# Four message-passing layers on one core: waits of the VectorE sums moved onto the adds, ScalarE's order in the first layer changed, gathers given other waits

## The chip, the cores and the metric

The kernel runs on one core of a Trainium2 chip. The metric is the device time of one execution in microseconds (us). The kernel before took 6296.3 us, the median of three runs (6295.16, 6296.30, 6305.07). A further execution was profiled; it took 6302.94 us.

## The reference, cut to what matters

A graph of 6250 nodes and 106250 edges, sorted by receiver, goes through four layers. Each computes messages from the rows of the senders and sums them at the receivers; each adds its result to the node features `x` (256 floats a node). All of it is in float32.

```
h = relu(layernorm(x))
# layer 0: a tensor product, its weights from a network of 4 layers on edge_attr_16
up  = h @ W_up;  tpw = silu(silu(silu(rbf @ M1) @ M2) @ M3) @ M4
m0  = tpw[0]*x0*sh0 + tpw[3]*<x1, sh1>/sqrt(3);   m1 = tpw[1]*x0*sh1 + tpw[2]*x1*sh0
msg = segment_sum(m, receiver);  linear maps, a polynomial, linear maps, batch norm;  x += ...
# layer 1: mean over the senders' rows
x += relu(batchnorm(segment_sum((h @ W_src)[src], dst) / max(deg, 1) + h))
# layers 2 and 3: attention with 8 heads of 32
alpha = leaky_relu(a_src[src] + a_dst[dst] (+ a_edge));  p = exp(alpha - segment_max)
out = segment_sum(xp[src] * p) / segment_sum(p);  x += layernorm(...)
```

## The kernel before, in words

The edges are cut into 880 steps of 128 (831 of edges, up to 49 more where a step must not cross a tile of 128 nodes). One step of a message-passing stage always does the same: GpSimd gathers the 128 senders' rows from HBM into SBUF with one indirect DMA; ScalarE, VectorE and TensorE turn them into messages; TensorE multiplies a 128x128 one-hot matrix (`sel`, the edge's place in its node tile) with the messages, which sums them by receiver into PSUM; VectorE adds that PSUM tile to `k.acc`, the accumulator of all 49 node tiles in SBUF, at a tile number that it reads into a register. The kernel has no scheduler: each engine's list of instructions is written out by hand, loops hold two or three batches a turn, and semaphores tie the engines together. An engine runs its list in order, so a wait holds all that stands behind it.

**First layer, `convolve` (tag c0), lines 997 to 1315.** Batches of 8 steps, 110 of them, each in two halves `m` of 4 steps. `t` is the batch. GpSimd (lines 1085 to 1100) gathers `rows`, two buffers of a batch; a half may be overwritten when `S["x"]` says that VectorE has read it (L1279). ScalarE has one list, `body` (L1150): `stage(q, t)` (L1113) takes the output of layer q of the radial network out of PSUM (`psM`), q = 0 to 3, for batches ahead of the current one; `spread` (L1125) makes `z`, the rows times the edge's spherical components, 12 activations a half; `scale` (L1134) scales the one-hots by the first component into `selk`, 4 activations; `rbf_load` (L1057) sends off a DMA on ScalarE's queue. TensorE: `last_layer` (L1199) gives the weights of a half in `psT` and signals `S["tp"]`; `multiply` (L1211, L1214) sums a half; `layer` (L1185, L1188) and `turn` (L1177) are the radial network. Its order in batch t: `last_layer(t+1, 0)`, `multiply(t, 0)`, layer 3 of t+2, layer 1 of t+3, `last_layer(t+1, 1)`, `multiply(t, 1)`, layer 2 of t+3, `turn(t+4)`. VectorE: `products` of a half (L1273 to L1283; the last signals `S["msg"]`, for which `last_layer` and the next `spread` of that half wait), `add` (L1300) and `select` (L1259), the one-hots of a batch. The order in batch t: `products(t,0)`, `add(t-1,1)`, `select(t+1)`, `products(t,1)`, `add(t,0)`.

**Second layer, `aggregate` (tag g1).** Batches of 8 steps, 110 of them. GpSimd gathers at L864, TensorE sums at L890 and L893, VectorE adds at L985 and L988.

**Attention, `gat` (tags g2 and g3).** Batches of 16 steps, 55 of them in each of two layers. Three row buffers. In batch t, VectorE does `score` (L2000 to L2004), the one-hots `oneT` (L1991), the maxima `within` (L2013 to L2024), then the four quarters of the adds of batch t-1, `add(t-1, at, q)` (L2084, L2087, 4 adds each), between them `between`, `differ`, and at the end `rescale` (L2093) and `weigh` (L2068, the messages of batch t, two halves of 8 steps). TensorE: `sums` of quarter 0 (L1871, L1874), `turn` (L1882), quarter 1, `edges_of` (L1888), quarter 2, `columns` (L1893), quarter 3, `spread` of the next batch (a load of 16 registers, L1851, then L1857), `factors` (L1902), `back` (L1909). PSUM holds two quarters of sums. GpSimd gathers batch t+1 at L1842; the dictionary `behind` gives it, in front of some gathers of a batch, a wait for a semaphore that TensorE signals: `dt` (`back`), `zt` (`turn`), `tb` (`edges_of`), `cc` (`columns`).

At every add, `v.wait_ge(S["acc"], ...)` stands in front of the expressions that compute the accumulator's address. In the profile the register work of the address carries the wait, and the add follows it.

Of the kernel before, what the change touches and what calls it, by code (L numbers as in the profile page):

```python
# [9 lines left out]
ALU = mybir.AluOpType  # L10
# [27 lines left out]
U = 16  # L38
# [99 lines left out]
def later(i):  # L138

    return not isinstance(i, int) or i > 0  # L140


def reach(eng, sem, value):
# [633 lines left out]
def aggregate(nc, k, tag, w_e, att_edge):  # L777
# [8 lines left out]
    with es:  # L786
# [168 lines left out]
        def _(v):  # L955
# [14 lines left out]
            def add(t, c, i, left):  # L970
                _, at = nc.values_load_multi_w_load_instructions(
                    k.node_tile[0:1, ds(t * U2, U2)], engines=[DVE], min_val=0, max_val=NT - 1,
                    skip_runtime_bounds_check_because="made in prepare() from counts of at most NT - 1")
                for half in range(2):
                    v.wait_ge(S["hb" if half else "ha"], t + 1)
                    of = psA[:, half]
                    for n in range(Q):
                        u = half * Q + n
                        if u == 0 and isinstance(t, int) and t == 0:
                            v.wait_ge(S["cl"], 5)  # L980
                        else:
                            v.wait_ge(S["acc"], t * U2 + u)
                        to = wide(k.acc[:, ds(at[u], 1), :])
                        if n == 3:
                            nc.vector.tensor_tensor(to, to, of[:, 2, 0:W], ALU.add).then_inc(S["acc"], 1)  # L985
                        else:
                            to = to.rearrange("p (o d) -> p o d", o=2)
                            nc.vector.tensor_tensor(to, to, of[:, 0:2, n * HALF:(n + 1) * HALF], ALU.add  # L988
                                                    ).then_inc(S["acc"], 1)

            eras(v, add)
            v.wait_ge(S["acc"], ST)
# [4 lines left out]
def convolve(nc, k, tag):  # L997
# [8 lines left out]
    with es:  # L1006
# [77 lines left out]
        @block.gpsimd  # L1084
        def _(g):
            for w in (m1, m2, m3):
                g.memset(w[:], 0.0).then_inc(S["wf"], 1)

            def gather(t, b, i):
                g.wait_ge(i_sem[b], i * 16 + 16)  # L1090
                for m in range(2):
                    if later(i):
                        g.wait_ge(S["x"], t * 2 + (m - 3))
                    g.sem_inc(S["go"], 1)
                    for n in range(4):
                        g.indirect_dma_start(rows[b][:, m, place(n), :], None, k.table,  # L1096
                                             bass.IndirectOffsetOnAxis(ap=idx[b][:, 4 * m + n:4 * m + n + 1], axis=0)
                                             ).then_inc(g_sem[b][m], 16)

            pairs(g, NBC, gather)  # L1100

        @block.scalar
        def _(a):
# [44 lines left out]
            scale(0, 0, 0, 0)  # L1148

            def body(t, b, i):  # L1150
                if is_one(t + 3):
                    stage(0, t + 3, 1 - b)
                    if is_one(t + 5):
                        rbf_load(a, t + 5, 1 - b)
                if is_one(t + 2):
                    stage(2, t + 2, b)
                spread(t, b, i, 1)
                scale(t, b, i, 1)
                if is_one(t + 2):
                    stage(3, t + 2, b)  # L1160
                if is_one(t + 3):
                    stage(1, t + 3, 1 - b)
                if is_one(t + 1):
                    spread(t + 1, 1 - b, i + b, 0)
                    scale(t + 1, 1 - b, i + b, 0)

            batches(a, body)
# [82 lines left out]
        def _(v):  # L1250
# [39 lines left out]
            def add(t, m, at):  # L1290

                for q in range(2):
                    v.wait_ge(S["mm"], t * 4 + (2 * m + q + 1))
                    for u in range(2):
                        if isinstance(t, int) and t + m + q + u == 0:
                            v.wait_ge(S["cl"], 1)
                        else:
                            v.wait_ge(S["acc"], t * UC + (4 * m + 2 * q + u))
                        to = wide(k.acc[:, ds(at[2 * q + u], 1), 0:D])
                        nc.vector.tensor_tensor(to, to, psA[:, q, u, :], ALU.add).then_inc(S["acc"], 1)  # L1300

            select(0, 0, 0)

# [434 lines left out]
def gat(nc, k, tag, edge, own):  # L1738
# [13 lines left out]
    with es:  # L1752
# [81 lines left out]
        def _(g):  # L1834
            def gather(t, b, i):
                g.wait_ge(ix[b], i * 16 + 16)
                behind = {0: S["dt"], 5: S["zt"], 7: S["tb"], 11: S["cc"]}
                for u in range(U):
                    if u in behind:
                        reach(g, behind[u], t)  # L1840
# [141 lines left out]
        def _(v):  # L1982
# [89 lines left out]
            def add(t, at, q):  # L2072
# [2 lines left out]
                of = psA[:, q % 2]  # L2075
                for n in range(Q):
                    u = q * Q + n
                    if u:
                        v.wait_ge(S["acc"], t * U + u)
                    else:  # L2080
                        v.wait_ge(S["rs"], t + 1)
                    to = wide(k.acc[:, ds(at[u], 1), :])
                    if n == 3:
                        nc.vector.tensor_tensor(to, to, of[:, 2, 0:RW], ALU.add).then_inc(S["acc"], 1)  # L2084
                    else:
                        to = to.rearrange("p (o d) -> p o d", o=2)
                        nc.vector.tensor_tensor(to, to, of[:, 0:2, n * HALF:(n + 1) * HALF], ALU.add).then_inc(S["acc"], 1)  # L2087

            def rescale(t, at):
                v.wait_ge(S["w"], t + 1)  # L2090
# [334 lines left out]
```

## Time and profile before

| | us |
|---|---|
| profiled execution, own time | 6302.94 |
| its span, first to last instruction | 6300.2 |
| PE (TensorE) busy | 4311.6 (68%) |
| DVE (VectorE) busy | 3984.9 (63%) |
| POOL (GpSimd) busy | 3481.8 (55%) |
| ACT (ScalarE) busy | 3123.6 (50%) |
| mean granted clock of TensorE | 0.836 of 2.4 GHz |

The first layer's loop lies at about 190 to 1765 us, the second's at 2030 to 3141, the attention loops at 3300 to 4630 and 4823 to 6168. A row of a timeline has the start, the time covered, the engine, the line, the operation, the tiles it writes and reads, how many instructions were merged (x3) and, in brackets, how long the engine had been idle and what ended it. "issue" is idle time for which the profile shows no cause. The granted clock is a share of 2.4 GHz; 0.5 is 1.2 GHz.

### The profile page before, as it was taken

The page shows a single profiled execution, that of the slowest core. Times are in us where ns is not written, and L with a number is a line of the kernel's source. Part 1 is how long each engine was busy: PE and PEld are TensorE (multiplying, and loading weights), DVE is VectorE, ACT ScalarE, POOL GpSimd, SP SyncE. Part 2 cuts the span into 40 slices and gives each one's busy share as a digit, 9 for nine tenths or more (in the row PEclk, how much of TensorE's full clock was granted, in tenths as well). Part 3 has the DMA queues.
Part 4 walks back from the last instruction along what each step waited for, and adds up shares of the span by engine and source line. Part 5 has one row for each costly group of instructions (what it writes and reads, how often), then busy time and mean ns, then how long its engine had stood idle before and what let it go on. Part 6 is the DMA issues. An engine that isn't in the chain of part 4 may idle for free. (4 is left out here: it accounts for less than half of the span.)

```text
span 6300.2 us, 93667 instructions
## 1 busy us (share of the span) xinstructions
PE 4311.6 (68%) x22227; PEld 3319.1 (53%) x22228; DVE 3984.9 (63%) x8362; ACT 3123.6 (50%) x8998; POOL 3481.8 (55%) x3592
## 2 busy tenths in 40 slices
PE   4788888888866666666565565665575656666666
PEld 2566666666655555555454454554533545555542
DVE  4577777777755333333376777767775767777777
ACT  3688888788835444444353333333343333333332
POOL 2456556556500777777606666666602666666650
PEclk8999999999978888888887777777787777777777
DMA  7333333333312555555424444444403444444432
GB/s 242 93 80 81 80 80 82 80 79 81 79 48 63 135 135 135 135 134 135 111 96 133 120 122 123 120 122 123 120 11 103 121 115 121 115 119 116 119 106 85
DMA packets 677756, 676.61 MB, mean 107 GB/s; under 512 B 457143, under 2 KB 546136, under 8 KB 675852
## 3 DMA queue, kind: packets, MB, share of 16 engines
q0 software_dynamic: 173552, 491.76, 27.7%
q1 hardware_dynamic: 363791, 153.85, 9.6%
q10 hardware_dynamic: 140316, 29.88, 2.3%
q8 instruction: 41, 0.67, 0.0%
q14 instruction: 56, 0.45, 0.0%
HBM read 616.96 MB, written 57.70 MB: 107 GB/s over the span
## 5 line engine op out<-in xcount | busy, mean ns | idle before, releaser
L1096 POOL DMA_INDIRECT c0rows<-rows,c0idx x880 | 930.8, 1058 | 626.9 <-DVE c0prod L1279 371.6
L1842 POOL DMA_INDIRECT g3rows<-sender_rows,g3idx x880 | 834.9, 949 | 711.3 <-issue 246.2
L1842 POOL DMA_INDIRECT g2rows<-sender_rows,g2idx x880 | 837.0, 951 | 573.3 <-issue 245.4
L864 POOL DMA_INDIRECT g1rows<-rows,g1idx x880 | 832.9, 946 | 558.2 <-DMA g1idx<-src_of 290.3
L1125 ACT ACTIVATE c0z<-c0rows,c0sh 128x128 f32<-128x128 f32 x2640 | 792.3, 389 | 0.0
L1874 PE MATMUL g3psA<-g3rows,g3sel 128*128 128x136 f32 x2640 | 459.9, 337 | 416.5 <-DVE g3rows L2068 289.7
L1874 PE MATMUL g2psA<-g2rows,g2sel 128*128 128x132 f32 x2640 | 446.2, 332 | 415.3 <-DVE g2rows L2068 287.9
L988 DVE TENSOR_TENSOR acc<-acc,g1psA 128x258 f32 x660 | 279.7, 424 | 698.3 <-PE g1psA L890 519.3
L893 PE MATMUL g1psA<-g1rows,g1sel 128*128 128x129 f32 x2640 | 470.9, 346 | 360.4 <-DMA g1rows<-rows,g1idx 320.0
L1874 PEld LDWEIGHTS g3psA<-g3rows,g3sel 128*128 128x128 f32 x2640 | 419.5, 238 | 467.3 <-issue 311.0
L893 PEld LDWEIGHTS g1psA<-g1rows,g1sel 128*128 128x128 f32 x2640 | 451.8, 257 | 404.0 <-issue 336.8
L1874 PEld LDWEIGHTS g2psA<-g2rows,g2sel 128*128 128x128 f32 x2640 | 407.3, 237 | 459.5 <-issue 304.3
L1211 PE MATMUL c0psA<-c0prod,c0selk 128*128 128x256 f32 x1760 | 561.8, 402 | 2.8 <-DVE acc L1300 1.5
L1214 PE MATMUL c0psA<-c0prod,c0sel 128*128 128x256 f32 x1760 | 538.8, 389 | 0.0
L2087 DVE TENSOR_TENSOR acc<-acc,g3psA 128x272 f32 x660 | 286.6, 434 | 286.8 <-PE g3psT L1909 218.2
L2087 DVE TENSOR_TENSOR acc<-acc,g2psA 128x264 f32 x660 | 281.3, 426 | 292.4 <-PE g2psT L1909 223.9
L1300 DVE TENSOR_TENSOR acc<-acc,c0psA 128x256 f32 x880 | 367.2, 417 | 97.2 <-DVE acc L1300 2.5
L1211 PEld LDWEIGHTS c0psA<-c0prod,c0selk 128*128 128x128 f32 x1760 | 326.0, 195 | 114.5 <-issue 41.1
L1199 PE MATMUL c0psT<-c0m,c0r 64*128 64x256 f32 x1760 | 250.0, 403 | 188.2 <-DVE c0prod L1283 188.2
L1214 PEld LDWEIGHTS c0psA<-c0prod,c0sel 128*128 128x128 f32 x1760 | 344.1, 196 | 49.7
L918 ACT ACTIVATE g1fT<-g1psF 128x512 f32<-128x512 f32 x104 | 62.1, 597 | 573.4 <-PE g1psA L890 573.4
L1113 ACT ACTIVATE c0r<-c0psM 128x512 f32<-128x512 f32 x330 | 197.2, 598 | 254.3 <-PE c0psM L1188 184.3
(439 smaller groups left out, 9033.4 us busy)
## 6 DMA issues: line engine op xcount, KB each, us to landing
g2bc<-dst_rows SPq DMA_DIRECT2D x55, 512.0 KB
g3bc<-dst_rows SPq DMA_DIRECT2D x55, 512.0 KB, 3.7
g1f<-in_edge_attr SPq DMA_DIRECT2D x103, 256.0 KB, 3.5
c0rows<-rows,c0idx POOLq DMA_INDIRECT x880, 2.7
g1rows<-rows,g1idx POOLq DMA_INDIRECT x880
g2rows<-sender_rows,g2idx POOLq DMA_INDIRECT x880
g3rows<-sender_rows,g3idx POOLq DMA_INDIRECT x880, 2.8
rbf_steps<-prep_extra POOLq DMA_DIRECT2D x7, 1024.0 KB, 9.1
```

Of the source, the lines that this page charges most:

```text
L864: g.indirect_dma_start(rows[b][:, u, 0:D], None, k.table, bass.IndirectOffsetOnAxis(ap=idx[b][:, u:u + 1], axis=0)).then_inc(r_sem[b], 16)
L893: ins = nc.tensor.matmul(to[:, o, n * HALF:(n + 1) * HALF], sel[b][:, u, :], rows[b][:, u, o * HALF:(o + 1) * HALF], start=True, stop=True)
L988: nc.vector.tensor_tensor(to, to, of[:, 0:2, n * HALF:(n + 1) * HALF], ALU.add).then_inc(S["acc"], 1)
L1096: g.indirect_dma_start(rows[b][:, m, place(n), :], None, k.table, bass.IndirectOffsetOnAxis(ap=idx[b][:, 4 * m + n:4 * m + n + 1], axis=0) ...
L1125: ins = nc.scalar.activation(z[:, m, place(n), 1 + x:5 + x:3, :], row[:, 0:2 + x:1 + x, :], ACT.Copy, scale=sh[b][:, 4 * m + n, 1 + x:2 + x])
L1199: ins = nc.tensor.matmul(psT[:, m, u, q, :], r3[b][half, (2 * m + q) * P:(2 * m + q + 1) * P], m4[half, :], start=True, stop=True)
L1211: nc.tensor.matmul(out, selk[:, m, n, :], prod[:, m, 0, place(n), :, :].rearrange("p k c -> p (k c)"), start=True, stop=False)
L1214: ins = nc.tensor.matmul(out, sel[b][:, 4 * m + n, :], prod[:, m, 1, place(n), :, :].rearrange("p k c -> p (k c)"), start=False, stop=True)
L1300: nc.vector.tensor_tensor(to, to, psA[:, q, u, :], ALU.add).then_inc(S["acc"], 1)
L1842: g.indirect_dma_start(rows[b][:, u, 0:TW], None, k.sender_rows, bass.IndirectOffsetOnAxis(ap=idx[b][:, u:u + 1], axis=0)).then_inc(gas[b] ...
L1874: ins = nc.tensor.matmul(to[:, o, n * HALF:(n + 1) * HALF], sel[:, u, :], rows[b][:, u, o * HALF:(o + 1) * HALF], start=True, stop=True)
L2087: nc.vector.tensor_tensor(to, to, of[:, 0:2, n * HALF:(n + 1) * HALF], ALU.add).then_inc(S["acc"], 1)
```

## The change

`known` puts a semaphore's value into a register. In the three stages' sums the wait for the preceding add is no longer an instruction ahead of the address, but sits on the add itself. In the first layer, ScalarE's `spread(t, 1)` comes ahead of stages 0 and 2, and `spread(t+1, 0)` ahead of stages 3 and 1; a gather of half m also waits for `S["tp"]`, that is for `last_layer` of the batch before and the same half. In attention, the wait for `cc` moves from ahead of the twelfth gather to ahead of the tenth, which deals the 16 gathers 5, 2, 2, 7 in place of 5, 2, 4, 5.

```diff
@@ -138,6 +138,11 @@
 def later(i):
 
     return not isinstance(i, int) or i > 0
+
+
+def known(eng, value):
+
+    return value if isinstance(value, int) else eng.lower_val(value)
 
 
 def reach(eng, sem, value):
@@ -976,17 +981,18 @@
                     of = psA[:, half]
                     for n in range(Q):
                         u = half * Q + n
-                        if u == 0 and isinstance(t, int) and t == 0:
-                            v.wait_ge(S["cl"], 5)
-                        else:
-                            v.wait_ge(S["acc"], t * U2 + u)
+                        ready = known(v, t * U2 + u)
                         to = wide(k.acc[:, ds(at[u], 1), :])
                         if n == 3:
-                            nc.vector.tensor_tensor(to, to, of[:, 2, 0:W], ALU.add).then_inc(S["acc"], 1)
+                            ins = nc.vector.tensor_tensor(to, to, of[:, 2, 0:W], ALU.add)
                         else:
                             to = to.rearrange("p (o d) -> p o d", o=2)
-                            nc.vector.tensor_tensor(to, to, of[:, 0:2, n * HALF:(n + 1) * HALF], ALU.add
-                                                    ).then_inc(S["acc"], 1)
+                            ins = nc.vector.tensor_tensor(to, to, of[:, 0:2, n * HALF:(n + 1) * HALF], ALU.add)
+                        if u == 0 and isinstance(t, int) and t == 0:
+                            ins._wait_ge(S["cl"], 5)
+                        else:
+                            ins._wait_ge(S["acc"], ready)
+                        ins.then_inc(S["acc"], 1)
 
             eras(v, add)
             v.wait_ge(S["acc"], ST)
@@ -1091,6 +1097,7 @@
                 for m in range(2):
                     if later(i):
                         g.wait_ge(S["x"], t * 2 + (m - 3))
+                        g.wait_ge(S["tp"], t * 2 + (m - 1))
                     g.sem_inc(S["go"], 1)
                     for n in range(4):
                         g.indirect_dma_start(rows[b][:, m, place(n), :], None, k.table,
@@ -1148,20 +1155,21 @@
             scale(0, 0, 0, 0)
 
             def body(t, b, i):
+                spread(t, b, i, 1)
+                if is_one(t + 2):
+                    stage(2, t + 2, b)
                 if is_one(t + 3):
                     stage(0, t + 3, 1 - b)
                     if is_one(t + 5):
                         rbf_load(a, t + 5, 1 - b)
-                if is_one(t + 2):
-                    stage(2, t + 2, b)
-                spread(t, b, i, 1)
                 scale(t, b, i, 1)
+                if is_one(t + 1):
+                    spread(t + 1, 1 - b, i + b, 0)
                 if is_one(t + 2):
                     stage(3, t + 2, b)
                 if is_one(t + 3):
                     stage(1, t + 3, 1 - b)
                 if is_one(t + 1):
-                    spread(t + 1, 1 - b, i + b, 0)
                     scale(t + 1, 1 - b, i + b, 0)
 
             batches(a, body)
@@ -1292,12 +1300,14 @@
                 for q in range(2):
                     v.wait_ge(S["mm"], t * 4 + (2 * m + q + 1))
                     for u in range(2):
+                        ready = known(v, t * UC + (4 * m + 2 * q + u))
+                        to = wide(k.acc[:, ds(at[2 * q + u], 1), 0:D])
+                        ins = nc.vector.tensor_tensor(to, to, psA[:, q, u, :], ALU.add)
                         if isinstance(t, int) and t + m + q + u == 0:
-                            v.wait_ge(S["cl"], 1)
+                            ins._wait_ge(S["cl"], 1)
                         else:
-                            v.wait_ge(S["acc"], t * UC + (4 * m + 2 * q + u))
-                        to = wide(k.acc[:, ds(at[2 * q + u], 1), 0:D])
-                        nc.vector.tensor_tensor(to, to, psA[:, q, u, :], ALU.add).then_inc(S["acc"], 1)
+                            ins._wait_ge(S["acc"], ready)
+                        ins.then_inc(S["acc"], 1)
 
             select(0, 0, 0)
 
@@ -1834,7 +1844,7 @@
         def _(g):
             def gather(t, b, i):
                 g.wait_ge(ix[b], i * 16 + 16)
-                behind = {0: S["dt"], 5: S["zt"], 7: S["tb"], 11: S["cc"]}
+                behind = {0: S["dt"], 5: S["zt"], 7: S["tb"], 9: S["cc"]}
                 for u in range(U):
                     if u in behind:
                         reach(g, behind[u], t)
@@ -2075,16 +2085,18 @@
                 of = psA[:, q % 2]
                 for n in range(Q):
                     u = q * Q + n
-                    if u:
-                        v.wait_ge(S["acc"], t * U + u)
-                    else:
-                        v.wait_ge(S["rs"], t + 1)
+                    ready = known(v, t * U + u if u else t + 1)
                     to = wide(k.acc[:, ds(at[u], 1), :])
                     if n == 3:
-                        nc.vector.tensor_tensor(to, to, of[:, 2, 0:RW], ALU.add).then_inc(S["acc"], 1)
+                        ins = nc.vector.tensor_tensor(to, to, of[:, 2, 0:RW], ALU.add)
                     else:
                         to = to.rearrange("p (o d) -> p o d", o=2)
-                        nc.vector.tensor_tensor(to, to, of[:, 0:2, n * HALF:(n + 1) * HALF], ALU.add).then_inc(S["acc"], 1)
+                        ins = nc.vector.tensor_tensor(to, to, of[:, 0:2, n * HALF:(n + 1) * HALF], ALU.add)
+                    if u:
+                        ins._wait_ge(S["acc"], ready)
+                    else:
+                        ins._wait_ge(S["rs"], ready)
+                    ins.then_inc(S["acc"], 1)
 
             def rescale(t, at):
                 v.wait_ge(S["w"], t + 1)
```

## Rows read from the trace of the kernel before

**Rows 1.** Windows of the first layer: each engine's busy time, granted clock, DMA share, GB/s.

```profile
240.00:1740.00 1500.00, 1321.07 (x6454) 997.03 (x6454) 1124.59 (x2227) 1207.47 (x3815) 898.77 (x848) 0.98 0.34 80
...
1006.00:1009.00 3.00, 3.00 (x14) 2.30 (x15) 2.54 (x5) 3.00 (x11) 2.39 (x3) 0.74 0.39 95
```

**Rows 2.** Single lines: count, ns minimum/median/maximum, first and last start in us, forms.

```profile
L1259 DVE TENSOR_TENSOR c0sel<-iota,dst_in x110: 1210/1216/1221, 194.1 to 1743.9; 128x1024 f32<-128x1024 f32 x110
...
L864 POOL DMA_INDIRECT g1rows<-rows,g1idx x880: 942/947/1057, 2029.7 to 3129.5; - x176
...
L2093 DVE SCALAR_TENSOR_TENSOR acc<-g2psT,acc x54: 431/432/434, 3360.4 to 4604.8; 128x264 f32 x54
```

**Rows 3.** Timeline of TensorE, one usual batch of the first layer.

```profile
1035.37 1.13 PE L1199 MATMUL c0psT<-c0m,c0r 64*128 64x256 f32 x8 [1.69 <-DVE c0prod L1283]
...
1039.99 1.02 PE L1188 MATMUL c0psM<-c0r,c0m 128*128 128x512 f32 x2
...
1047.33 0.27 PE L1177 MATMUL c0psM<-ident,c0rbf 128*128 128x128 f32 x1
```

**Rows 4.** Timeline of VectorE, the same batch.

```profile
1032.16 0.42 DVE L1273 TENSOR_TENSOR c0z<-c0z 128x256 f32<-128x256 f32 x1 [2.42 <-ACT c0z L1125]
...
1033.17 0.95 DVE L1279 TENSOR_TENSOR c0prod<-c0psT,c0rows 128x768 f32<-128x768 f32 x1
...
1041.72 2.10 DVE L1300 TENSOR_TENSOR acc<-acc,c0psA 128x256 f32 x4
...
1046.07 0.42 DVE L1273 TENSOR_TENSOR c0z<-c0z 128x256 f32<-128x256 f32 x1 [2.25 <-ACT c0z L1125]
```

**Rows 5.** Timeline of ScalarE, the same batch.

```profile
1035.02 3.60 ACT L1125 ACTIVATE c0z<-c0rows,c0sh 128x128 f32<-128x128 f32 x12
...
1038.52 1.26 ACT L1134 ACTIVATE c0selk<-c0sel,c0sh 128x128 f32<-128x128 f32 x4
...
1041.13 0.60 ACT L1113 ACTIVATE c0r<-c0psM 128x512 f32<-128x512 f32 x1 [1.34 <-PE c0psM L1188]
...
1042.43 3.60 ACT L1125 ACTIVATE c0z<-c0rows,c0sh 128x128 f32<-128x128 f32 x12
```

**Rows 6.** Timeline of GpSimd, the same batch.

```profile
1034.91 0.94 POOL L1096 DMA_INDIRECT c0rows<-rows,c0idx  x1 [2.89 <-DVE c0prod L1279]
...
1037.40 1.88 POOL L1096 DMA_INDIRECT c0rows<-rows,c0idx  x1 [0.30 <-issue]
```

**Rows 7.** DMA issues of the page: count, us from issue to landing.

```profile
c0rows<-rows,c0idx POOLq DMA_INDIRECT x880, 2.7
```

**Rows 8.** Timeline of VectorE, one batch of the first attention layer.

```profile
3909.06 0.29 DVE L2018 SCALAR_TENSOR_TENSOR g2sc<-g2zz 128x128 f32<-128x128 f32 x1
...
3909.39 0.43 DVE L2021 TENSOR_TENSOR_SCAN g2fwd<-g2ln,g2sc 128x128 f32<-128x128 bf16 x1
...
3915.30 0.43 DVE L2084 TENSOR_TENSOR acc<-acc,g2psA 128x264 f32 x1
...
3923.55 1.57 DVE L2087 TENSOR_TENSOR acc<-acc,g2psA 128x264 f32 x3 [4.79 <-PE g2psT L1909]
```

**Rows 9.** Timeline of TensorE, the same batch.

```profile
3904.43 3.00 PE L1874 MATMUL g2psA<-g2rows,g2sel 128*128 128x132 f32 x12 [5.29 <-DVE g2rows L2068]
...
3914.36 0.60 PE L1893 MATMUL g2psT<-ones,g2inc 1*128 1x1 f32 x4
...
3915.78 1.62 PE L1874 MATMUL g2psA<-g2rows,g2sel 128*128 128x132 f32 x12 [0.82 <-DVE acc L2084]
...
3920.12 2.09 PE L1857 MATMUL g2psE<-recv,g2oneT 128*128 x16 [2.28 <-issue]
...
3922.84 0.47 PE L1909 MATMUL g2psT<-ident,g2df 128*128 128x128 f32 x1
```

**Rows 10.** Timeline of GpSimd, the same batch.

```profile
3909.32 0.94 POOL L1842 DMA_INDIRECT g2rows<-sender_rows,g2idx  x1 [3.44 <-PE g2psT L1882]
...
3914.33 0.95 POOL L1842 DMA_INDIRECT g2rows<-sender_rows,g2idx  x1 [0.30 <-issue]
```

## The prediction, made before the changed kernel was run

> **What bounds the kernel now.** I read the windows by stage first, then single lines for their period, then one batch of each stage engine by engine. No engine is busy over the whole span; the program is four message-passing stages, each with its own limit.
>
> The first layer is a loop of 110 batches. From its first to its last `select` it takes 1743.9 - 194.1 = 1549.8 us, 14.2 us a batch [rows 2], with TensorE at a granted clock of 0.98 and busy 88% of the stretch [rows 1]. In a usual batch TensorE works without a break from 1035.37 to 1047.33 + 0.27 = 1047.60, that is 12.23 us, and then waits: 1.69 us of idle stand before each round, ended by VectorE's last product [rows 3]. VectorE has itself waited, 2.42 and 2.25 us, for ScalarE's `z` [rows 4]. ScalarE wrote `z` late because it stood 1.34 us at a stage of the radial network that needs TensorE's third layer (start 1039.99), then did another stage, and only then began `spread` at 1042.43 [rows 3, 5]. That closes a ring: TensorE's products and third layer, ScalarE's stages, `spread`, VectorE's products, TensorE. It has the length of the batch, 1046.07 - 1032.16 = 13.91 us [rows 4]. The mean of 14.2 is above it through the filling at the start and through a spell of lower granted clock (0.74 over three us at 1006 [rows 1]) that makes about one batch in seven longer by some 1.7 us (0.25 of mean times seven).
>
> The aggregation stage is GpSimd's: 880 gathers start over 3129.5 - 2029.7 = 1099.8 us, 1.25 us each, 8 a batch, without a hole [rows 2]. Nothing in the change shortens that queue, so I count nothing for it.
>
> The two attention layers take (4604.8 - 3360.4)/53 = 23.5 us a batch of 16 steps [rows 2]. A chain runs through them. After its adds 4 to 7, VectorE frees a PSUM half (3915.30 + 0.43 = 3915.73); TensorE's last sums, which had stood 0.82 us for it, start at 3915.78; behind them come a register load and the spread matmuls (3920.12), the factors and `back` (3922.84 + 0.47); VectorE, idle 4.79 us, then does adds 12 to 15 (3923.55), the rescale, the products and again `score` [rows 8, 9].
>
> **The change, part by part.**
>
> *Waits at the sums.* In a chain of adds each waits for the one before. Three of them cover 1.57 us at 0.43 each [rows 8]: a pitch of (1.57 - 0.43)/2 = 0.57, so 0.14 us between end and start. The wait sits on the register instruction that computes the address, and the add can only follow it. Two dependent operations whose wait is on the second one itself stand closer: 3909.06 + 0.29 = 3909.35 to 3909.39, 0.04 us [rows 8]. The change computes both registers first and puts the wait on the add, so each chained add should win 0.14 - 0.04 = 0.10 us (0.11 before rounding of the rows). Bounds: 0 if the register work does not run ahead, up to 0.14 if the hole goes entirely, and a loss of some 0.06 if the extra register value is not covered by the add of 0.43 us ahead of it. I take 0.11, as the neighbour row is the same engine, the same kind of semaphore and the same batch.
>
> What is on the path: of the four groups of adds in a batch, group 0 releases the third sums, group 1 the last sums, group 3 stands ahead of the rescale; group 2 lies in VectorE's 4.79 us hole and counts nothing. Three gaps in each of three groups, 9 x 0.11 = 1.0 us a batch. TensorE's 0.82 us of standing between third and last sums shrinks to 0.5, so it is not yet late [rows 9]. With 53 intervals and a tail a layer, both layers give 2 x 53 x 1.0 = 106, less a little for `score`, which on half of its way waits for TensorE at half clock (twelve matmuls in 3.00 us at 3904.43, against 1.62 at 3915.78 [rows 9]): 104 us. In the first layer VectorE gains 6 x 0.11 = 0.7 us a batch, but it is not what bounds; in the aggregation 0. Both are hidden, behind TensorE and behind the gathers.
>
> The Trainium skill (VectorE: DVE Perf Modes, "The DRAIN you can't avoid") says that a semaphore after every operation costs nothing beyond the pipeline flush, as eight copies took the same time with and without. By it the hole would be the flush, moving a wait would win nothing, and this term would be 0; the two gaps in rows 8, 0.14 and 0.04 us behind operations of one engine, speak against that reading here, since the flush would be in both.
>
> *First layer: `spread` ahead of the exits.* `spread(t,1)` moves ahead of stages 0 and 2 and of the load of `rbf` on ScalarE's queue, `spread(t+1,0)` ahead of stages 3 and 1. So `spread(t+1,0)` no longer stands behind TensorE's third layer: it can start after `scale(t,1)`, at 1038.52 + 1.26 = 1039.78 in place of 1042.43, and would end before VectorE is through its adds (1041.72 + 2.10 = 1043.82) [rows 4, 5]. The ring opens. What bounds then is the longest queue:
> - TensorE: 12.23 us a batch [rows 3];
> - ScalarE: two spreads at 3.5 (1035.02 to 1038.52), two scales of 1.26, three stages near 0.55, a short one with the load's issue near 0.7: 11.8 [rows 5];
> - VectorE: 13.91 less the idle of 2.25: 11.7, less 0.7 by the waits: 11.0 [rows 4];
> - GpSimd: 8 x 1.25 and one gather stretched to 1.88: 10.9 [rows 6].
>
> TensorE is late next. What it needs from the moved steps: stage 2 now comes behind a spread of 3.5 us, and the third layer waits for it 4.6 us into TensorE's round (1039.99 - 1035.37). Stage 0 can start when `turn` has ended, at 0.2 in the round; stage 2 ends 1.2 later, at 1.4: 3 us to spare. ScalarE then does scale to 2.7, spread to 6.2, stages 3 and 1 (third layer over at 5.6) to 7.3, scale to 8.5, the next spread to 12.1, and meets the end of `turn` at 12.2. The load of `rbf` goes out by up to 3.5 us later, for a use two batches on. I take 12.35: 12.23 and 0.1 for handovers. Floor: 12.23; ceiling: ScalarE's 11.8 with its four waits exposed at 0.3 each, 13.0.
>
> Of the 109 intervals I count 106 as steady: 106 x (13.91 - 12.35) = 165 us. The spells come by time, one in about 99 us (seven batches of 14.2), so 13 in place of 15: 2 x 1.7 = 3 us more. Gain 168 us (bounds 106 x 0.91 = 96, and 106 x 1.68 + 3 = 181).
>
> *Gathers behind TensorE's output.* Each half of a gather batch gets a second wait, for `last_layer` of the batch before. Behind it in GpSimd's queue are its four gathers and all later ones; who waits for those is `spread`. The release moves from L1279's end (1034.12, gather at 1034.91, so 0.79 from release to start) to the end of `last_layer`, 2.4 us later for half 0 and about 4 for half 1, that one standing behind multiply and two network layers [rows 3, 4, 6]. Start to landed is then 3 x 1.25 + 0.9 + 2.7 = 7.4 us [rows 6, 7]: 1.9 + 7.4 = 9.3 into the round, for a spread one whole round further, at 12.3 + 2.7 = 15. Cover 5.7 us for half 0; for half 1, 8.4 + 7.4 = 15.8 against 20.8. Cost 0; if the cover were gone, each us would count 108 times.
>
> *Five, two, two, seven.* The tenth gather of an attention batch, at 3914.33 [rows 10], now waits for the column matmuls (3914.36 + 0.60 [rows 9]) and 0.79 of release, 3915.75: 1.4 late. Seven gathers of 1.25 end at 3924.5, against `back` at 3923.3: the next batch's first five go up to 0.7 late and are caught up by the 3.44 us that GpSimd idles before its sixth [rows 10]. The last of the seven starts at 3923.25 and has landed 2.7 later, at 3926.0 (the first layer's time to landing [rows 7]); who waits for it is the next `score`, which stands behind VectorE's products, and these end after TensorE's first sums have begun, 5.29 us after `back` at 3928.6 [rows 9]: a cover of 2.6 us or more. Cost 0; where `back` comes earlier the cover is thinner, so I keep +20 us as the upper bound.
>
> **The sum.** 168 + 104 = 272 us. The profiled execution took 6302.9 (span 6300.2), 6.6 above the median 6296.3, within the spread of the runs shown (6295 to 6305): 6031 from the one, 6024 from the other. I take 6022, nearer to the median, with which the result will be compared.
>
> **Rivals.**
> - *The ring opens but ScalarE holds* (its waits exposed, or `stage 2` late for the third layer): a batch of 12.7 to 13.2. For it: ScalarE at 11.8 is only 0.4 below TensorE. Against: its waits end early in the layout above. Gain 75 to 128 there, time 6064 to 6117. Chance 0.16.
> - *The moved waits win nothing*: the register work is exposed, or the hole belongs to the adds themselves (the rule cited would have it so). Only the first layer gains, 168 us: 6128. Against: the 0.04 us gap. Chance 0.06.
> - *TensorE's clock turns better*: shorter holes in attention (5.29 us before the first sums [rows 9]) keep more of a batch at 2.4 GHz in place of 1.2; first sums at full speed would take 1.4 us less. One batch in three gaining it, 36 of 106: 50 us more, 5972 or below. Chance 0.1.
> - *TensorE's clock turns worse*, ending slower than before: in attention the last sums and the spread, 3915.78 to 3922.8, run at full clock now; if half-clock stretches fell on them and on the third sums, 5.7 us of matmuls would double. That beats the gain of 272 from 2.6 us a batch on, in 106 batches. At 3 us: 6342. For it: the stretches move with the batch. Against: they follow TensorE's holes, which keep their place. Chance 0.03.
> - *The change doesn't do what it says*: the order leaves the ring closed by something I don't see, and holds 13.9: only the 104 stay, 6192. Chance 0.04.
> The forecast itself, 5985 to 6060, has 0.61.
>
> **How the numbers follow.** 5975 to 6115 takes in the forecast, ScalarE's rival, and leaves out 0.07 below and about 0.13 above. A change of 0.2% (12.6 us) is what can be told from none. Slower 0.04, the clock's 0.03 and 0.01 for a stall that I don't see; same 0.01, if gains and such a stall cancel; faster 0.95.
>
> **What would show it.** Right: three chained adds cover about 1.35 us in place of 1.57; TensorE's idle before L1199 falls from 1.69 to near 0 and VectorE's `z` waits go; `select` to `select` 12.3 us; attention batches 1.0 us shorter; 880 aggregation gathers over 1100 us as before. Wrong: waits of ScalarE for gathered rows, or of TensorE's L1188 for ScalarE; a first-layer pitch above 13; a granted clock in attention off from before.

## The result and the profile after

The changed kernel takes 5969.35 us (median of 8 runs, 5966.46 to 5977.35) against 6298.65 us of the kernel before (8 runs beside it, 6295.16 to 6305.48): ratio 0.9477, interval 0.9466 to 0.9487, 329 us less. The forecast was 6022 us in a range of 5975 to 6115. The direction, the ring of the first layer and the waits at the sums came out as argued. What brings the spells (short stretches in which TensorE's granted clock is at the lower of its two levels) didn't, nor did the length of TensorE's round, and the time lies 5.7 us below the range. Its profiled execution took 5969.85 us, with a span of 5968.1.

Single lines of the kernel after, as in [rows 2] (count, ns minimum/median/maximum, first and last start):

```profile
L1267 DVE TENSOR_TENSOR c0sel<-iota,dst_in x110: 1207/1216/1219, 192.0 to 1522.2; 128x1024 f32<-128x1024 f32 x110
...
L869 POOL DMA_INDIRECT g1rows<-rows,g1idx x880: 942/947/1011, 1809.2 to 2908.9; - x176
...
L2105 DVE SCALAR_TENSOR_TENSOR acc<-g2psT,acc x54: 431/432/434, 3138.3 to 4324.8; 128x264 f32 x54
L2105 DVE SCALAR_TENSOR_TENSOR acc<-g3psT,acc x54: 431/432/434, 4605.9 to 5821.2; 128x264 f32 x54
```

The kernel before, the rescale of attention layer 3, beside [rows 2]:

```profile
L2093 DVE SCALAR_TENSOR_TENSOR acc<-g3psT,acc x54: 431/432/434, 4884.0 to 6152.2; 128x264 f32 x54
```

By these lines the 332.1 us between the two spans (6300.2 and 5968.1) fall so:

| stretch, first to last start | before | after | difference | forecast |
|---|---|---|---|---|
| first layer, `select` | 1549.8 | 1330.2 | -219.6 | -168 |
| aggregation, 880 gathers | 1099.8 | 1099.7 | -0.1 | 0 |
| attention layer 2, rescale | 1244.4 | 1186.5 | -57.9 | -52 |
| attention layer 3, rescale | 1268.2 | 1215.3 | -52.9 | -52 |
| all else | | | -1.6 | 0 |

Nearly all that was missed, 51.6 of 60 us, lies in the first layer.

Windows of the kernel after: the first layer and the two attention loops (the stretch, its length, busy time of PE, PEld, DVE, ACT and POOL with their counts, granted clock, DMA share, GB/s):

```profile
240.00:1500.00 1260.00, 1260.00 (x6331) 958.24 (x6330) 1097.02 (x2178) 1179.37 (x3735) 812.96 (x830) 1.00 0.40 93
3140.00:4320.00 1180.00, 754.59 (x4419) 630.67 (x4420) 870.77 (x1843) 460.57 (x1368) 795.71 (x831) 0.76 0.45 126
4640.00:5820.00 1180.00, 776.19 (x4372) 649.98 (x4371) 865.89 (x1853) 458.82 (x1386) 773.13 (x809) 0.73 0.44 120
```

The two attention loops of the kernel before, stretches of the same length:

```profile
3380.00:4560.00 1180.00, 713.61 (x4207) 594.11 (x4207) 830.46 (x1752) 438.98 (x1304) 761.99 (x802) 0.77 0.44 122
4900.00:6080.00 1180.00, 722.34 (x4189) 598.32 (x4187) 832.81 (x1767) 439.73 (x1323) 745.66 (x787) 0.77 0.43 118
```

TensorE is busy 1260 of 1260 us: it is the bound of the first layer now, with a granted clock of 1.00 where [rows 1] had 0.98. ScalarE is busy 94% of the stretch, so it runs close behind.

Timeline of TensorE of the kernel after, one batch of the first layer:

```profile
1000.88 1.14 PE L1207 MATMUL c0psT<-c0m,c0r 64*128 64x256 f32 x8
...
1005.50 1.02 PE L1196 MATMUL c0psM<-c0r,c0m 128*128 128x512 f32 x2
...
1012.82 0.27 PE L1185 MATMUL c0psM<-ident,c0rbf 128*128 128x128 f32 x1
1013.02 0.92 PE L1207 MATMUL c0psT<-c0m,c0r 64*128 64x256 f32 x6
```

No row of it carries idle time; the 1.69 us of [rows 3] are gone. From the first row to the last it is 1013.02 - 1000.88 = 12.14 us. The next round starts 0.20 us after the start of `turn` (L1185), before its 0.27 us are over.

Timeline of VectorE of the kernel after, the same batch:

```profile
1000.14 0.88 DVE L1305 TENSOR_TENSOR acc<-acc,c0psA 128x256 f32 x2 [0.85 <-PE c0psA L1222]
1000.93 1.22 DVE L1267 TENSOR_TENSOR c0sel<-iota,dst_in 128x1024 f32<-128x1024 f32 x1
1002.07 0.42 DVE L1281 TENSOR_TENSOR c0z<-c0z 128x256 f32<-128x256 f32 x1
...
1005.13 1.77 DVE L1305 TENSOR_TENSOR acc<-acc,c0psA 128x256 f32 x4
...
1012.28 0.87 DVE L1305 TENSOR_TENSOR acc<-acc,c0psA 128x256 f32 x2 [0.83 <-PE c0psA L1222]
1013.08 1.22 DVE L1267 TENSOR_TENSOR c0sel<-iota,dst_in 128x1024 f32<-128x1024 f32 x1
```

The waits for `z` of [rows 4] are gone: L1281 follows without idle. VectorE now waits at its adds, for TensorE's sums. Four chained adds cover 1.77 us where [rows 4] had 2.10, which is 0.11 a gap.

Timeline of ScalarE of the kernel after, the same batch:

```profile
1002.75 3.60 ACT L1132 ACTIVATE c0z<-c0rows,c0sh 128x128 f32<-128x128 f32 x12
1006.56 0.60 ACT L1120 ACTIVATE c0r<-c0psM 128x512 f32<-128x512 f32 x1 [0.20 <-PE c0psM L1196]
...
1009.11 3.60 ACT L1132 ACTIVATE c0z<-c0rows,c0sh 128x128 f32<-128x128 f32 x12
```

The stage that had stood 1.34 us in [rows 5] stands 0.20 us, behind a `spread` in place of ahead of it.

Timeline of VectorE of the kernel after, one attention batch:

```profile
3688.49 1.35 DVE L2094 TENSOR_TENSOR acc<-acc,g2psA 128x264 f32 x3
3689.88 0.43 DVE L2091 TENSOR_TENSOR acc<-acc,g2psA 128x264 f32 x1
...
3698.34 1.36 DVE L2094 TENSOR_TENSOR acc<-acc,g2psA 128x264 f32 x3 [5.32 <-PE g2psT L1919]
```

Timeline of TensorE of the kernel after, the same batch:

```profile
3679.79 3.00 PE L1884 MATMUL g2psA<-g2rows,g2sel 128*128 128x132 f32 x12 [4.96 <-DVE g2rows L2078]
...
3690.37 1.62 PE L1884 MATMUL g2psA<-g2rows,g2sel 128*128 128x132 f32 x12 [0.39 <-DVE acc L2091]
...
3694.71 2.12 PE L1867 MATMUL g2psE<-recv,g2oneT 128*128 x16 [2.28 <-issue]
```

Timeline of GpSimd of the kernel after, the same batch:

```profile
3684.67 0.94 POOL L1852 DMA_INDIRECT g2rows<-sender_rows,g2idx  x1 [2.09 <-PE g2psT L1892]
...
3690.77 1.01 POOL L1852 DMA_INDIRECT g2rows<-sender_rows,g2idx  x1 [1.40 <-PE g2psT L1903]
...
3698.34 0.95 POOL L1852 DMA_INDIRECT g2rows<-sender_rows,g2idx  x1 [0.30 <-PE g2psT L1919]
```

Three chained adds cover 1.35 us where [rows 8] had 1.57. TensorE's idle ahead of the last sums fell from 0.82 to 0.39, so TensorE still waits there. The tenth gather now stands 1.40 us, and the wait ahead of the sixth is 2.09 in place of 3.44 [rows 10]: the delay moved and added nothing. The first sums take 3.00 us as in [rows 9].

### The profile page after: what moved, and what is told of

Read it like the earlier page. It is cut to its first block and busy times, and to the rows that moved or that the text cites. A ratio compares the mean times of both kernels' runs of the same rounds, so it can differ in the third digit from the quotient of the medians.

```text
span 5968.1 us, 90473 instructions
## 1 busy us (share of the span) xinstructions
PE 4307.7 (72%) x22227; PEld 3333.1 (56%) x22228; DVE 3974.1 (67%) x8362; ACT 3119.8 (52%) x8998; POOL 3424.8 (57%) x3592
## 5 line engine op out<-in xcount | busy, mean ns | idle before, releaser
L1103 POOL DMA_INDIRECT c0rows<-rows,c0idx x880 | 862.2, 980 | 481.3 <-issue 342.9
L1884 PE MATMUL g3psA<-g3rows,g3sel 128*128 128x136 f32 x2640 | 474.6, 344 | 341.6 <-DVE g3rows L2078 268.4
L1884 PEld LDWEIGHTS g3psA<-g3rows,g3sel 128*128 128x128 f32 x2640 | 435.7, 247 | 394.5 <-issue 293.3
L1219 PE MATMUL c0psA<-c0prod,c0selk 128*128 128x256 f32 x1760 | 546.8, 392 | 1.9 <-DVE acc L1305 1.9
L1222 PE MATMUL c0psA<-c0prod,c0sel 128*128 128x256 f32 x1760 | 523.7, 379 | 0.0
L1141 ACT ACTIVATE c0selk<-c0sel,c0sh 128x128 f32<-128x128 f32 x880 | 279.7, 390 | 3.4 <-PE c0psA L1222 0.2
L938 ACT ACTIVATE g1sel<-iota,dst_in 128x128 f32<-128x128 f32 x880 | 267.7, 389 | 7.1 <-PEq L78 5.3
```

Of the source, the lines that this page charges most:

```text
L1141: ins = nc.scalar.activation(selk[:, m, n, :], sel[b][:, 4 * m + n, :], ACT.Copy, scale=sh[b][:, 4 * m + n, 0:1])
L1219: nc.tensor.matmul(out, selk[:, m, n, :], prod[:, m, 0, place(n), :, :].rearrange("p k c -> p (k c)"), start=True, stop=False)
L1222: ins = nc.tensor.matmul(out, sel[b][:, 4 * m + n, :], prod[:, m, 1, place(n), :, :].rearrange("p k c -> p (k c)"), start=False, stop=True)
L1884: ins = nc.tensor.matmul(to[:, o, n * HALF:(n + 1) * HALF], sel[:, u, :], rows[b][:, u, o * HALF:(o + 1) * HALF], start=True, stop=True)
```

## The experiments

Ratios are to the kernel before. "After" is 5969 us.

**The waits alone** (the kernel before with the change's hunks at the three `add` only, in each of them as here):

```diff
-                    if u:
-                        v.wait_ge(S["acc"], t * U + u)
...
+                    ready = known(v, t * U + u if u else t + 1)
...
+                        ins._wait_ge(S["acc"], ready)
```

> The kernel before with only the waits at the sums moved (all three stages), ScalarE's order and the gathers' waits as before. Theory: chained adds go from a pitch of 0.57 to 0.46 us, attention batches get 1.0 to 1.1 us shorter in 106 intervals, the first layer and the aggregation stay: 6298.65 less 106 to 117, so 6182 to 6193. Rival, the waits win nothing: 6298. Rival, they carry part of the first layer's gain too: below 6170.

Measured: 6187.88 us beside 6301.56, ratio 0.9819 (0.9802 to 0.9835), 114 us less. The first layer keeps its time: `select` runs from 191.1 to 1740.4, 1549.3 us. The gain is attention's alone: its two layers fall by 57.4 and 52.6 us.

**ScalarE's order alone** (before, with the hunk in `body`):

```diff
             def body(t, b, i):
+                spread(t, b, i, 1)
+                if is_one(t + 2):
+                    stage(2, t + 2, b)
...
                 scale(t, b, i, 1)
+                if is_one(t + 1):
+                    spread(t + 1, 1 - b, i + b, 0)
```

> The kernel before with only ScalarE's order in the first layer changed. Theory (TensorE's round of 12.14 us bounds, and the spells of half clock come from TensorE's holes, so they go with the holes): the first layer's select-to-select mean falls from 14.2 to 12.2 us, no spell of half clock in it, 6298.65 less 215 to 225, so 6074 to 6084. Rival (spells come by time): 13 spells stay, 6298.65 less 190, 6105 to 6110. Rival (the order needs the faster adds or the gathers' new wait): pitch above 12.6, time above 6130.

Measured: 6084.49 us, ratio 0.965 (0.9634 to 0.9666), 217 us less. Its single line of `select` and its window of the first layer:

```profile
L1260 DVE TENSOR_TENSOR c0sel<-iota,dst_in x110: 1212/1216/1219, 190.7 to 1522.1; 128x1024 f32<-128x1024 f32 x110
```

```profile
240.00:1500.00 1260.00, 1260.00 (x6331) 958.34 (x6330) 1092.89 (x2179) 1179.26 (x3735) 838.28 (x832) 1.00 0.42 93
```

1331.4 us, within about 1 us of the whole change: the order alone brings all of the first layer's gain, with VectorE's adds and GpSimd's queue as they were.

**The gathers' edits alone** (before, with both new waits of GpSimd):

```diff
+                        g.wait_ge(S["tp"], t * 2 + (m - 1))
...
-                behind = {0: S["dt"], 5: S["zt"], 7: S["tb"], 11: S["cc"]}
+                behind = {0: S["dt"], 5: S["zt"], 7: S["tb"], 9: S["cc"]}
```

> The kernel before with only the gathers' waits changed (last_layer's signal in the first layer, tenth in place of twelfth gather in attention). Theory: hidden, within 4 us of 6298.65. Rival: the tenth gather's wait makes attention faster or slower by 0.1 us a batch, 10 us; rival: the late gathers hold spread, over 6310.

Measured: 6299.72 us, ratio 0.9996 (0.9986 to 1.0005). Nothing. The three parts add up: 114 + 217 + 2 = 333 against 329.

**The gathers' edits taken out of the changed kernel**, one at a time. First the wait for `tp`:

```diff
-                        g.wait_ge(S["tp"], t * 2 + (m - 1))
```

> The changed kernel without the gathers' new wait for last_layer in the first layer. Theory (gathers have microseconds of cover either way): within 4 us of 5969. Rival (the wait keeps gathers off VectorE's select and so is worth something): 5975 to 5990.

Then the gathers dealt 5, 2, 4, 5 again:

```diff
-                behind = {0: S["dt"], 5: S["zt"], 7: S["tb"], 9: S["cc"]}
+                behind = {0: S["dt"], 5: S["zt"], 7: S["tb"], 11: S["cc"]}
```

> The changed kernel, with attention's gathers dealt 5, 2, 4, 5 as before. Theory (gathers have cover, the wait's place counts for nothing): within 5 us of 5969. Rival (the later release of seven gathers costs or saves a tenth of a us a batch): 10 us either way.

Measured: 5968.01 us, ratio 0.9472 (0.9455 to 0.9489), and 5965.18 us, ratio 0.9471 (0.9458 to 0.9484). Neither edit is worth anything that shows in either kernel.

**TensorE's hole filled in the kernel before.** Behind `turn` TensorE waits for ScalarE's exit of it and then does nine transposes that nobody reads:

```diff
+                if not isinstance(t, int) or t > 3:
+                    pe.wait_ge(S["rx"], t + 1)
+                    for f in range(9):
+                        nc.tensor.transpose(psM[:, b, (1 + f % 3) * P:(2 + f % 3) * P], k.ident[:, :], k.ident[:, :])
```

> The kernel before, with TensorE's hole at the end of each round of the first layer filled: after turn it waits for ScalarE's stage 0 and then does nine more 128x128 transposes into a free part of psM (about 1 us), whose results nobody uses. The round itself keeps its 13.9 us. Theory (spells of half clock come from the hole): the 15 batches of 15.6 us become 13.9, the first layer's loop 22 to 26 us shorter, 6273 to 6277, granted clock 1.0 through the loop. Rival (spells come by time): no batch changes, 6298, or above by what the filling delays.

Measured: 6274.69 us, ratio 0.9958 (0.9941 to 0.9974), 27 us less with more work. Its single line of `select` and its window:

```profile
L1263 DVE TENSOR_TENSOR c0sel<-iota,dst_in x110: 1211/1217/1219, 191.9 to 1715.3; 128x1024 f32<-128x1024 f32 x110
```

```profile
240.00:1500.00 1260.00, 1217.16 (x6347) 925.13 (x6346) 962.85 (x1905) 1033.08 (x3263) 769.55 (x727) 1.00 0.35 82
```

The ring stays at 13.9 us a batch, but the granted clock is 1.00 in place of 0.98 and the long batches are gone: 1523.4 us in place of 1549.8. The length of this stretch repeats well (1549.3 us with the waits alone, 1549.9 with the gathers' edits alone), so the 26.4 us are the filling's. The spells of the kernel before cost that much, and they don't come by time: with the hole filled and the batch as long, they are gone.

**A short hole put into the changed kernel** (TensorE waits for ScalarE's exit of `turn`, and does no extra work):

```diff
+                if not isinstance(t, int) or t > 3:
+                    pe.wait_ge(S["rx"], t + 1)
```

> The changed kernel, with one wait more on TensorE in the first layer: after turn it waits until ScalarE's stage 0 has read the result, so that a hole of 0.8 to 1 us opens in each round; no work is added. Theory (holes bring the spells of half clock): the pitch grows to about 13 us and spells of 3.4 us at 1.2 GHz come back in the loop, at least some five; 5969 plus 90 to 130, 6060 to 6100. Rival (a hole under some size brings none): granted clock stays 1.0, the pitch alone grows, 5969 plus 85 to 100.

Measured: 6095.45 us, ratio 0.967 (0.9653 to 0.9688). The waits of TensorE over 240 to 1500 us (us in total, times, longest) and the window:

```profile
PE c0psT L1209 <- ACT c0rT L1120: 104.5, 94, 1.4
```

```profile
240.00:1500.00 1260.00, 1155.52 (x5772) 875.84 (x5772) 1004.98 (x1987) 1074.83 (x3403) 720.95 (x758) 1.00 0.36 85
```

The time is in the range expected, but for another reason: there is no spell in this stretch, the clock stays at 1.00. The batch alternates between 13.0 and 13.6 us. The holes of 1.1 us (104.5 / 94) in 109 batches are 121 us, nearly the whole loss of 126. The rival had the clock right and the size too small (85 to 100). The theory that any such hole brings spells fell, so a wider hole was tried.

**A wider hole in the changed kernel** (the wait is for ScalarE's `scale`):

```diff
+                if not isinstance(t, int) or t > 3:
+                    pe.wait_ge(S["sk"], t * 2 - 4)
```

> The changed kernel, with TensorE held after turn until ScalarE's following scale is done: a hole of about 2 us in each round of the first layer, and no work added. A hole of up to 1.4 us in a round of 13.3 had brought no spell of half clock, one of 1.69 in a round of 13.9 (the kernel before) had brought 15. Theory (a large enough hole brings spells): pitch 14.2 to 14.6 us, and spells of 3.4 us at 1.2 GHz in the loop; 6195 to 6240. Rival (something else in the old order brought them, not the hole): granted clock 1.0 through the loop.

Measured: 6316.06 us, ratio 1.0027 (1.0017 to 1.0037), slower than the kernel before by 0.27% and above the range expected. TensorE's waits, and windows: the first layer, and four us without and with a spell:

```profile
PE c0psT L1209 <- ACT c0selk L1141: 194.9, 82, 2.8
```

```profile
240.00:1500.00 1260.00, 1067.42 (x4964) 803.37 (x4965) 867.28 (x1706) 924.38 (x2928) 614.61 (x650) 0.94 0.31 73
...
1036.00:1040.00 4.00, 4.00 (x25) 3.11 (x24) 3.85 (x8) 3.12 (x9) 0.70 (x1) 1.00 0.11 33
...
1048.00:1052.00 4.00, 4.00 (x14) 3.24 (x13) 0.84 (x2) 0.75 (x3) 3.09 (x4) 0.64 0.26 72
```

With 2.4 us of hole (194.9 / 82) the spells are back, 44 of them in these 1260 us. In the two short windows TensorE is busy throughout; it starts 25 matmul instructions at a clock of 1.00 and 14 at 0.64, though not of the same shapes. The mean batch is (1873.6 - 190.4)/109 = 15.44 us, 3.2 above that of the changed kernel (1330.2/109 = 12.20), of which the hole itself is 2.4.

**TensorE given more to do** (after, the third layer of the network computed twice, the second time over the first):

```diff
+                    if q == 3:
+                        nc.tensor.matmul(psM[:, b, :], m3[:, :], r2[b][:, :], start=True, stop=True)
```

> The changed kernel, with the radial network's third layer computed twice on TensorE (the same result written twice), 0.86 us of work more a round. Theory (TensorE's round bounds the first layer): pitch 12.14 to 13.0 us, 5969 plus 92 = 6061. Rival (ScalarE, at 11.8, or GpSimd bounds it): pitch grows by under 0.5 us, below 6025.

Measured: 6061.03 us, ratio 0.9618 (0.9596 to 0.964), 92 us more than after. `select` runs from 191.1 to 1616.1, 95 us longer than after and all on the path: TensorE is the bound.

**One group of adds put back in the old form**, group 1 and, in a second kernel, group 2 (the same with `q == 2`):

```diff
-                    ready = known(v, t * U + u if u else t + 1)
+                    if q == 1:
+                        v.wait_ge(S["acc"], t * U + u)
+                    ready = None if q == 1 else known(v, t * U + u if u else t + 1)
```

> The changed kernel, with the four adds of quarter 1 in attention put back to the old form (wait on the register work). Theory (quarter 1 lies on the chain to TensorE's last sums): 3 gaps x 0.11 x 106 batches = 35 us more, 6000 to 6008. Rival (the gain comes from VectorE's total, whichever adds are shorter, spread evenly over four quarters): 110/4 = 28, which q2 put back would show as well.

> The changed kernel, with the four adds of quarter 2 in attention put back to the old form. Theory (quarter 2 lies in VectorE's idle time ahead of back): no change, within 5 us of 5969. Rival (all quarters count): 28 us more.

Measured: group 1 at 5999.57 us, ratio 0.9525 (0.9512 to 0.9538), 30 us more than after; group 2 at 5965.93 us, ratio 0.9467 (0.9454 to 0.9479), nothing. So the one is on the path and the other hidden, as the prediction had it. How group 1's 30 us divide was not expected: 28 of them in layer 2 (3138.9 to 4353.6, 1214.7 us) and 4 in layer 3. Its windows of the two loops:

```profile
3140.00:4320.00 1180.00, 747.49 (x4313) 629.96 (x4314) 852.08 (x1796) 451.06 (x1336) 787.00 (x821) 0.73 0.45 124
4640.00:5820.00 1180.00, 725.86 (x4359) 596.31 (x4357) 866.46 (x1847) 458.14 (x1382) 779.23 (x820) 0.80 0.44 123
```

Against the kernel after, the clock fell in the first (0.76 to 0.73), and rose in the second (0.73 to 0.80). It would fit that TensorE's half-clock stretches fall elsewhere in a batch after a small shift, and so give or take some 0.2 us a batch against the 0.33 expected; no run tried this.

**A register load at another address.** Each fourth attention batch is some 3 us shorter in both kernels, and in each fourth the load of 16 registers is short. The rows of `node_of` lie 17 words apart; the experiment puts them 20 apart, and the table's size, its filling and VectorE's load are changed alike:

```diff
+KS = 20
...
-                    k.node_of[0:1, ds(t * K, U)], engines=[PE], min_val=0, max_val=NT - 1,
+                    k.node_of[0:1, ds(t * KS, U)], engines=[PE], min_val=0, max_val=NT - 1,
```

> The changed kernel, with the table of tile numbers of the attention batches laid out at 20 words a batch in place of 17, so that each register load starts at a multiple of 16 bytes. Theory (a register load of 3.8 us in three batches of four, 1.1 us in the fourth, goes by the address, and TensorE's load lies on attention's chain): all loads near 1.1 us on TensorE and 1.35 on VectorE, every batch near 20.4 us; 5969 less 80 x 2.9 = 232, so 5735 to 5760, less if GpSimd (16 x 1.25 = 20.0 us a batch) becomes the bound. Rival (the fourth batch is short for another reason): 5969.

Measured: 5716.14 us (5710.62 to 5717.54), ratio 0.9069 (0.9052 to 0.9086): 253 us below the changed kernel, the fastest of all that ran, and 19 us below the range expected (5735 to 5760), which rested on a gain of 232 us. The load's single line in the kernel after, and in this one:

```profile
L1861 PEldq TENSOR_LOAD <-node_of x110: 1104/3802/3827, 3090.0 to 5792.4; - x110
```

```profile
L1862 PEldq TENSOR_LOAD <-node_of x110: 1102/1108/1292, 3089.2 to 5540.7; - x110
```

The rescale's lines of this kernel:

```profile
L2106 DVE SCALAR_TENSOR_TENSOR acc<-g2psT,acc x54: 432/433/434, 3134.5 to 4202.4; 128x264 f32 x54
L2106 DVE SCALAR_TENSOR_TENSOR acc<-g3psT,acc x54: 432/433/434, 4482.9 to 5566.2; 128x264 f32 x54
```

Timeline of TensorE of this kernel, the end of a batch, and of GpSimd, two of its gathers:

```profile
3713.37 1.62 PE L1885 MATMUL g2psA<-g2rows,g2sel 128*128 128x132 f32 x12 [0.46 <-DVE acc L2092]
3714.83 0.61 PE L1882 MATMUL g2psA<-g2rows,g2sel 128*128 128x264 f32 x2
3715.27 1.83 PE L1868 MATMUL g2psE<-recv,g2oneT 128*128 x16
```

```profile
3707.87 0.98 POOL L1853 DMA_INDIRECT g2rows<-sender_rows,g2idx  x1 [0.30 <-issue]
3709.15 0.95 POOL L1853 DMA_INDIRECT g2rows<-sender_rows,g2idx  x1 [0.30 <-issue]
```

The median load fell from 3.80 to 1.11 us, and the 2.28 us of "issue" idle ahead of the `spread` matmuls are gone. GpSimd, which had stood for TensorE, now starts a gather every 1.25 us or a little later (1.28 in the rows), behind idle of no more than its usual 0.30 almost throughout. The mean batch of 16 gathers is (4202.4 - 3134.5)/53 = 20.15 us in layer 2 and (5566.2 - 4482.9)/53 = 20.44 in layer 3, that is 1.26 and 1.28 a gather. By this GpSimd has become the bound of attention as it is of the aggregation; no run gave it more or less to do.

## Why the prediction was off, point by point

1. *A ring bounds the first layer, and the new order opens it.* Right. The order alone brought 217 us, and both of its marks, TensorE's 1.69 us and VectorE's waits for `z`, went.
2. *TensorE is late next.* Right: it is busy 1260 of 1260 us, and work added there came out in the time. **The size of its round was wrong.** I had measured 12.23 to the end of `turn` and put 0.1 of handovers on it. The round is 12.14: the successor starts 0.20 us after `turn`'s start and not 0.27, and nothing is handed over on an engine that never waits. (12.35 - 12.14) x 106 = 22 us.
3. *"The spells come by time, one in about 99 us", so that 3 us were to be gained.* **This step failed.** Filling TensorE's hole, with the batch left at 13.9 us, took the spells away and 26.4 us with them; in the changed kernel there is neither a hole nor a spell from 240 to 1500 us. That is 23 us more than the forecast had. The last 6 us of the first layer's 51.6 are what is left, the three of 109 batches at its start and end for which the forecast had no gain. The bounds failed as well: their top, a gain of 181 us in the first layer, rested on the same 12.23 and the same spells, and 219.6 were measured. With 104 in attention that top gives some 6011 us; the range reached 36 us lower, to 5975, and the time went below even that.
4. *Nine gaps of 0.11 us a batch in attention, 104 us.* Right within 7 us: 110.8 us by the rescale's lines, 1.05 us a batch. Why layer 2 gained 5 us more than layer 3 stays open. The waits alone gave 114 us by the medians, with an uncertainty of some 10. TensorE stands 0.39 us ahead of its last sums where I had 0.5.
5. *Group 2 counts nothing; group 1 is on the path.* Right, by the two kernels that put them back: 0 us and 30 us. Group 1 was expected at 35 us. Groups 0 and 3 weren't taken apart, so their share of the 110.8 is not shown.
6. *Aggregation 0; gathers behind `tp` 0; five, two, two, seven 0.* Right. The tenth gather stands the 1.40 us that were worked out, and the wait ahead of the sixth takes it up.
7. *The sum.* 168 + 104 = 272 from 6296.3 is 6024; the 6022 put down is below both sums given for it, by 2 us and 9. Nothing hangs on that.
8. *Rivals.* ScalarE didn't hold: its stage waits 0.20 us, and TensorE never waits. "The moved waits win nothing" fell: 114 us. The hole between two adds had been 0.14 us and is (1.35 - 0.43)/2 - 0.43 = 0.03. The Trainium skill (VectorE: DVE Perf Modes, "The DRAIN you can't avoid") has a semaphore cost nothing beyond the flush between operations. For a wait on the operation itself the 0.03 us here fit it; a wait on the register work ahead of the operation costs 0.11 us more, and there the trace differs. The time reached is that of "TensorE's clock turns better" (5972 or below), but by chance and not by its way: that was to happen in attention, where the first sums still take 3.00 us and the clock went from 0.77 and 0.77 to 0.76 and 0.73. A granted clock in attention off from before was named as a sign of being wrong, and layer 3 shows it; what it cost there was not measured. The clock turned better in the first layer, where I had priced it at 3 us.

## What to carry to other kernels

A round of a busy engine is measured from start to start, not to the end of its last instruction, and gets no handover added once the engine never waits. Where the granted clock dips in a loop with a periodic hole, as it did here, ask whether the dips hang on the hole, and fill the hole with useless work to see: here both went together. A wait for the operation just ahead, with address work between, belongs on the operation and not on the address work, but it pays only in the groups whose end someone is waiting for.

## What the runs showed of the hardware

- Spells at the lower of TensorE's two clocks came with the wider holes of the first layer (240 to 1500 us): none with no hole (12.14 us a batch), none with holes of 1.1 us on average and 1.4 at most (13.3 us), one batch in seven with 1.69 us (13.9 us), none at the same 13.9 us with that hole filled, 44 in 1260 us with 2.4 us (15.4 us). Period and busy time differ between the kernels too, and only the filled hole holds the period fixed, so this is what these kernels showed, not a rule.
- A load of 16 registers from SBUF takes 3.80 us or 1.10, by where it starts. With rows 68 bytes apart one in four is short, with rows 80 bytes apart all are; this fits a start at a multiple of 16 bytes, which only these two spacings have tested. VectorE's load of 17 does the same (medians 3.83 and 1.35 us). The Trainium skill (Runtime: NRT & Kernel Launch, "Instruction fetch mechanics") puts a register load at some 200 ns a register, even in bulk; an estimate from that figure is 3.2 us for 16. The long loads here, from SBUF, come to 238 ns a register and the short ones to 69, so the trace agrees roughly in the one case and not in the other.
